# Balancing a 4x4 matrix per token: product and sum as one scan, and the sums copied by ScalarE

### What does this kernel compute?

```python
def sinkhorn_log(logits, num_iters=50, tau=0.1):
    Z = logits / tau                       # one 4x4 matrix per token
    def step(carry, _):
        u, v = carry
        u = -jax.nn.logsumexp(Z + v[..., None, :], axis=-1)
        v = -jax.nn.logsumexp(Z + u[..., :, None], axis=-2)
        return ((u, v), None)
    (u, v), _ = jax.lax.scan(step, (u0, v0), None, length=num_iters)
    return jnp.exp(Z + u[..., :, None] + v[..., None, :])

H_res = (1.0 - g) * I + g * sinkhorn_log(H_res_logits)
x_pre = jnp.einsum('btnc,btn->btc', x_streams, softmax(H_pre_logits))
y = x_pre @ W_branch
x_mixed = jnp.einsum('btij,btjc->btic', H_res, x_streams)
out = x_mixed + jnp.einsum('btc,btn->btnc', y, softmax(H_post_logits))
```

### What was edited?

K is held twice in PSUM, once by rows and once by columns, each value behind a zero, 64 elements for both tiles. A scan (state = factor x state + term) runs over the pairs: on the zero the state is multiplied by one factor, on the K by the next. The first factor of a pair is the other side's sum, the second is the reciprocal of the sum before it; a zero factor starts each group anew. So the state at the end of a group is the weighted sum times the other side's last sum. After each scan ScalarE copies its eight ends, spread over four, into the first factors of the other scan, and DVE writes 24 reciprocals into the second factors. The additional common factor is taken out in logarithms behind each round. The diagonals for x_pre and the scaling of the branch move from ScalarE to GpSimd; ScalarE takes x_pre and the branch out of PSUM between copies of the first round, behind turns 6, 8, 12 and 14. Left out below are the constants for these turns and the names of semaphores.

```diff
--- before.py
+++ after.py
@@ -298,6 +300,7 @@
         h2T = hring[:, 2:6].rearrange("p a (b t) -> p (a b) t", t=TM)
         prod = dt_sb[:, 12:14]
         preT = dt_sb[:, 12].rearrange("p (q c) -> p q c", q=MT)
+        branch_sb = dt_sb[:, 13].rearrange("p (q c) -> p q c", q=MT)
         sq_out = hring[:, 0:2].rearrange("p a t -> p (a t)")
         yp = hring[:, 2:6].rearrange("p (q a) t -> p q (a t)", q=MT)
 
@@ -306,6 +309,20 @@
         xres = u_sb[:, 0:4].rearrange("p (q a) t -> p q (a t)", q=MT)
         Tb = xc_sb[:, 8, 0:MT * S * S]
         Kb, Zb = (ps[6 + i][:, 0:MT * S * S] for i in range(2))
+
+        PAIRS = 2 * MT * S * S
+        kernels = [ps[6 + i][:, PAIRS:2 * PAIRS] for i in range(2)]
+        sums = [xc_sb[:, 11, PAIRS * i:PAIRS * (i + 1)] for i in range(2)]
+        factors = [xc_sb[:, 11, PAIRS * (2 + i):PAIRS * (3 + i)] for i in range(2)]
+        row_values = kernels[0].rearrange("p (q i j e) -> p q i j e", q=MT, i=S, j=S)[:, :, :, :, 1]
+        col_values = kernels[1].rearrange("p (q j i e) -> p q i j e", q=MT, i=S, j=S)[:, :, :, :, 1]
+        ends = [t.rearrange("p (q i x) -> p q i x", q=MT, i=S)[:, :, :, 2 * S - 1] for t in sums]
+        def factor_view(side):
+            return factors[side].rearrange("p (q o j e) -> p q o j e", q=MT, o=S, j=S)
         Ub, Vb, Mb, Sb_, ub, vb, lnu, lnv = (xc_sb[:, 9, 8 * i:8 * i + MT * S] for i in range(8))
         Pb, Eb = (xc_sb[:, 9, 64 + 16 * i:64 + 16 * i + MT * 2 * S] for i in range(2))
         pm, psu = (xc_sb[:, 9, 96 + 4 * i:96 + 4 * i + MT * 2] for i in range(2))
@@ -1021,27 +1038,44 @@
                 second_squares(tt)
 
+            Zv = Zb.rearrange("p (q i j) -> p q i j", q=MT, i=S)
             requests = [[(rs1, rs0, ACT.Ln, 1.0), (rs1, rs1, ACT.Exp, -0.5)], [(Eb, Pb, ACT.Exp, 1.0)],
                         [(Tb, Kb, ACT.Exp, 1.0)], [(Sb_, Sb_, ACT.Ln, 1.0)],
-                        [(Tb, Kb, ACT.Exp, 1.0)], [(Sb_, Sb_, ACT.Ln, 1.0)], [(Kb, Zb, ACT.Exp, 1.0)]]
-            requests += [[(lnu, ub, ACT.Ln, 1.0), (lnv, vb, ACT.Ln, 1.0)], [(Kb, Zb, ACT.Exp, 1.0)]] * 3
+                        [(Tb, Kb, ACT.Exp, 1.0)], [(Sb_, Sb_, ACT.Ln, 1.0)], [(row_values, Zv, ACT.Exp, 1.0)]]
+            lnuv = [t.rearrange("p (q i) -> p q i", q=MT) for t in (lnu, lnv)]
+            requests += [[(lnuv[0], ends[0], ACT.Ln, 1.0), (lnuv[1], ends[1], ACT.Ln, 1.0)], [(row_values, Zv, ACT.Exp, 1.0)]] * 3
             first_turn = 6
-            def branch():
-                for tt in range(MT):
-                    for j in range(S):
-                        ins = act.activation(diag[:, S * tt + j, :], idn[:], ACT.Copy, scale=Hall[:, tt, S * S + j:S * S + j + 1])
-                    ins.then_inc(s["pre_diag"], 1)
-                for tt in range(MT):
-                    act.wait_ge(s["pre_turned"], tt + 1)
-                    act.activation(preT[:, tt], ps[4 + tt][:, 0:C], ACT.Copy).then_inc(s["pre_ev"], 1)
-                for tt in range(MT):
-                    act.wait_ge(s["branch_mm"], tt + 1)
-                    for i in range(S):
-                        w = S * S + S + i
-                        ins = act.activation(yp[:, tt, i * C:(i + 1) * C], ps[2 + tt][:, 0:C], ACT.Copy, scale=Hall[:, tt, w:w + 1])
-                    ins.then_inc(s["y_scaled"], 1)
+            chained = [0]
+            def copy_ends(side):
+                chained[0] += 1
+                act.wait_ge(s["chain_done"], chained[0])
+                ends_in = ends[side].rearrange("p q (o j) -> p q o j", o=1).to_broadcast([P, MT, S, S])
+                act.activation(factor_view(side)[:, :, :, :, 0], ends_in, ACT.Copy).then_inc(s["chain_copied"], 1)
+            def take_pre(tt):
+                act.wait_ge(s["pre_turned"], tt + 1)
+                act.activation(preT[:, tt], ps[4 + tt][:, 0:C], ACT.Copy).then_inc(s["pre_ev"], 1)
+            def take_branch(tt):
+                act.wait_ge(s["branch_mm"], tt + 1)
+                act.activation(branch_sb[:, tt], ps[2 + tt][:, 0:C], ACT.Copy).then_inc(s["branch_ev"], 1)
+            def copies(r):
+                act.activation(col_values, Zv, ACT.Exp).then_inc(s["kernel_turned"], 1)
+                turns = ITERS - 1 - 2 * REFRESH if r == 2 else REFRESH
+                for turn in range(turns):
+                    copy_ends(0)
+                    if turn < turns - 1:
+                        copy_ends(1)
+                    if r == 0 and turn in TAKE_PRE:
+                        take_pre(TAKE_PRE.index(turn))
+                    if r == 0 and turn in TAKE_BRANCH:
+                        take_branch(TAKE_BRANCH.index(turn))
 
             for k, request in enumerate(requests):
                 act.wait_ge(s["ask"], k + 1)
@@ -1051,8 +1085,8 @@
                         own.link(ins)
                     else:
                         ins.then_inc(s["answer"], 1)
-                if k == first_turn:
-                    branch()
+                if k in (first_turn, first_turn + 2, first_turn + 4):
+                    copies((k - first_turn) // 2)
 
             act.wait_ge(s["ask"], len(requests) + 1)
             for i in range(ON_PE * S):
@@ -1135,6 +1169,11 @@
 
             for kt in range(SIDE_OUT[-1] + 1, KD):
                 low_out_w(kt)
+            pool.wait_ge(s["ask"], PRE_ASK)
+            for tt in range(MT):
+                for j in range(S):
+                    ins = pool.tensor_scalar(diag[:, S * tt + j, :], idn[:], Hall[:, tt, S * S + j:S * S + j + 1], None, ALU.mult)
+                ins.then_inc(s["pre_diag"], 1)
             pool.wait_ge(s["h2_done"], MT)
             pool.wait_ge(s["ask"], BALANCE_ASK)
             for part in range(5):
@@ -1145,7 +1184,11 @@
                     g = rows[:, 3, i * C:(i + 1) * C].rearrange("p (o c) -> p o c", o=1).to_broadcast([P, S, C])
                     pool.tensor_tensor(gated[tt][:, i].rearrange("p (j c) -> p j c", j=S), h2[:, tt].rearrange("p (j c) -> p j c", j=S), g, ALU.mult)
             for tt in range(MT):
-                pool.wait_ge(s["y_scaled"], tt + 1)
+                pool.wait_ge(s["branch_ev"], tt + 1)
+                for i in range(S):
+                    w, cols = S * S + S + i, slice(i * C, (i + 1) * C)
+                    ins = pool.tensor_scalar(yp[:, tt, cols], branch_sb[:, tt], Hall[:, tt, w:w + 1], None, ALU.mult)
+                own.link(ins)
                 own.link(pool.tensor_tensor(yp[:, tt], yp[:, tt], rows[:, 3], ALU.mult))
                 pool.tensor_tensor(x1[:, tt], x1[:, tt], yp[:, tt], ALU.add).then_inc(s["x1_done"], 1)
 
@@ -1443,6 +1486,10 @@
             def red_i(dst, a, op):
                 return dve.tensor_reduce(flat(dst), a.rearrange("p (q i j) -> p q j i", i=S, j=S), AX, op)
 
+            for k in kernels:
+                own.mark(dve.memset(k[:, 0:PAIRS:2], 0.0))
+            for f in factors:
+                own.mark(dve.memset(f[:, 1:PAIRS:2 * S], 0.0))
             dve.wait_ge(s["ffn_in"], 16 * 3)
             dve.wait_ge(s["ssq2_done"], 2 * MT)
             dve.wait_ge(s["dve_own"], own.n)
@@ -1476,43 +1523,53 @@
             own.link(dve.scalar_tensor_tensor(Vb, Sb_, -1.0, Mb, ALU.mult, ALU.subtract))
             ask(tt_i(Zb, Zb, Vb, ALU.add))
 
-            def halves(t):
-                n = t.shape[1] // 2
-                return [t[:, 0:n], t[:, n:2 * n]]
-            Kh, Th, Sh, uh, vh = [halves(t) for t in (Kb, Tb, Sb_, ub, vb)]
-            def balance(last):
-                steps = [lambda a: tt_i(Th[a], Kh[a], vh[a], ALU.mult),
-                         lambda a: red_j(Sh[a], Th[a], ALU.add),
-                         lambda a: dve.reciprocal(uh[a], Sh[a]),
-                         lambda a: tt_j(Th[a], Kh[a], uh[a], ALU.mult),
-                         lambda a: red_i(Sh[a], Th[a], ALU.add),
-                         lambda a: dve.reciprocal(vh[a], Sh[a])]
-                for k, step in enumerate(steps):
-                    for a in range(2):
-                        dve.wait_ge(s["dve_own"], own.n - 1)
-                        ins = step(a)
-                        if last and k == len(steps) - 1 and a:
-                            last(ins)
-                        else:
-                            own.mark(ins)
+            chained = [0]
+            def chain(side):
+                return dve.tensor_tensor_scan(sums[side], factors[1 - side], kernels[side], 0.0, ALU.mult, ALU.add)
+            def invert(side):
+                ends_in = ends[side].rearrange("p q (o j) -> p q o j", o=1)[:, :, :, 0:S - 1].to_broadcast([P, MT, S, S - 1])
+                return dve.reciprocal(factor_view(side)[:, :, :, 1:S, 1], ends_in)
+            def balance(first, last):
+                for side in range(2):
+                    dve.wait_ge(s["dve_own"], own.n)
+                    if not (first and side == 0):
+                        dve.wait_ge(s["chain_copied"], chained[0])
+                    if side == 1 and first:
```

(31 more changed lines are left out.)

### What did one profiled run look like?

One profiled execution on the slowest core, in us unless ns is written; L12 is line 12 of the kernel. 1 busy time (PEld: TensorE's weight loads), 2 busy tenths in 40 slices (PEclk: granted clock), 3 DMA queues, 4 the chain that ended last, 5 costly groups with the idle time before them and its releaser, 6 DMA issues. The chain is left out here.

```text
span 608.0 us, 6788 instructions; the slowest of 8 cores (597.5 to 608.0 us)
## 1 busy us (share of the span) xinstructions
PE 472.5 (78%) x1984; PEld 312.6 (51%) x1984; DVE 513.9 (85%) x1142; ACT 355.9 (59%) x590; POOL 419.6 (69%) x189
## 2 busy tenths in 40 slices
PE   2489999998599977994898996787969999440037
PEld 0367778875466655652555653345434458430026
DVE  4788774543999999988899999999997976799996
ACT  2323333336889899789887898898753432520003
POOL 0636786313999999995898997998898630199500
PEclk9999999998799998997999997999997888565558
DMA  7999522102553452287358688676445310000001
GB/s 220 335 328 295 168 82 101 38 1 54 156 91 93 94 108 65 84 226 209 80 154 214 159 239 175 193 185 174 94 106 129 111 36 0 1 1 1 1 2 69
DMA packets 25624, 74.02 MB, mean 122 GB/s; under 512 B 4067, under 2 KB 4707, under 8 KB 24564
## 3 DMA queue, kind: packets, MB, share of 16 engines
q1 hardware_dynamic: 25588, 73.59, 45.0%
HBM read 72.50 MB, written 1.08 MB: 121 GB/s over the span
## 5 line engine op out<-in xcount | busy, mean ns | idle before, releaser
L1132 POOL TENSOR_TENSOR vy<-u_sb,bbc 128x1024 f32<-128x1024 f32 x128 | 301.2, 2390 | 53.0 <-DVE hring L1291 26.0
L1291 DVE TENSOR_TENSOR_SCAN hring<-bank_pair,vy 128x512 f32<-128x512 f32 x256 | 291.0, 1200 | 14.2 <-ACT bank_pair L924 7.3
L924 ACT ACTIVATE bank_pair<-dt_sb,alog 128x512 f32<-128x512 f32 x256 | 176.1, 689 | 56.2 <-DVE hring L1291 54.5
L588 PE MATMUL bank<-tmp,idn 128*128 128x512 f32 x220 | 109.3, 621 | 2.9 <-DVE zth L1308 2.2
L574 PE MATMUL bank<-idn,hring 128*128 128x128 f32 x512 | 73.0, 289 | 46.0 <-DVE hring L1291 45.9
L574 PEld LDWEIGHTS bank<-idn,hring 128*128 128x128 f32 x512 | 60.5, 147 | 80.3 <-DVE hring L1291 73.6
L462 PE MATMUL bank<-hT_part,w_parts 128*128 128x512 f32 x384 | 93.5, 399 | 5.1 <-POOL hT_part L1074 4.2
L462 PEld LDWEIGHTS bank<-hT_part,w_parts 128*128 128x128 f32 x384 | 72.3, 191 | 23.4 <-POOL hT_part L1074 5.8
L884 ACT ACTIVATE tmp<-bank,ccm 128x512 f32<-128x512 f32 x110 | 74.2, 675 | 3.5 <-PE bank L574 3.5
L1067 POOL TENSOR_TENSOR w_parts<-wring,w_parts 128x1024 fp32r<-128x1024 f32 x16 | 39.3, 2465 | 28.0 <-ACT w_parts L783 18.5
L588 PEld LDWEIGHTS bank<-tmp,idn 128*128 128x128 f32 x220 | 39.5, 200 | 32.5 <-issue 26.5
(11 more groups left out here) (197 smaller groups left out, 606.7 us busy)
## 6 DMA issues: line engine op xcount, KB each, us to landing
wring<-in_w_in SPq DMA_DIRECT2D x32, 512.0 KB, 3.8
wring<-in_w_mod SPq DMA_DIRECT2D x32, 512.0 KB, 6.1
bbc<-b_rows SPq DMA_DIRECT2D x63, 256.0 KB, 5.8
dt_sb<-in_w_mod_cols SPq DMA_DIRECT2D x8, 1024.0 KB, 14.8
wring<-in_w_out SPq DMA_DIRECT2D x14, 512.0 KB, 4.7
vy<-in_x SPq DMA_DIRECT2D x4, 512.0 KB, 7.4
u_sb<-in_x SPq DMA_DIRECT2D x1, 1024.0 KB, 14.4
xc_sb<-in_w_out SPq DMA_DIRECT2D x2, 512.0 KB, 9.5
```

Source lines behind the costliest of these rows:

```text
L588: pe.matmul(ps[2 + tt][:], idn[:], weighed(step, tt), start=(n == 0), stop=(n == N - 1 or step == PE_SUMS - 1)).then_inc(s["acc_done"], 1)
L924: act.activation(ps[6 + i % 2][:], dt_sb[:, kt, :], ACT.Exp, scale=alog[:, kt, n:n + 1]).then_inc(s["da_ready"], 1)
L1132: pool.tensor_tensor(vy[:, i % VR:i % VR + 2], u_sb[:, kt % UR:kt % UR + 2], b, ALU.mult).then_inc(s["v_ready"], 1)
L1291: dve.tensor_tensor_scan(hring[:, i % HR], ps[6 + i % 2][:], vslot(i), 0.0, ALU.mult, ALU.add).then_inc(s["scan_done"], 1)
```

### How fast was the old version?

| | before |
|---|---|
| median of 3 runs | 609.97 us (607.91 to 622.08) |
| profiled execution | 609.79 us |
| its span, slowest core | 608.0 us |
| DVE busy | 513.9 us (85%) |
| PE busy | 472.5 us (78%) |
| POOL busy | 419.6 us (69%) |
| ACT busy | 355.9 us (59%) |
| the chain that ended last, DVE's share | 13% |

### What did the forecast say?

One serial chain on DVE, balancing, was taken to set the end where the change acts. From 610.0 us, 5.1 saved over 49 turns against 0.4, 0.6 and 0.2 added gave net -3.9: 606.0 us, range 600 to 611.

### Did it help?

Change in run time: +0.89%.

| | before | after |
|---|---|---|
| median | 609.58 us (607.91 to 622.08, 8 runs) | 615.39 us (612.96 to 632.93, 8 runs) |
| ratio after to before | 1 | 1.0089, 95% interval 1.0058 to 1.0120 |
| DVE instructions, busy | 1142, 513.9 us | 757, 510.3 us |
| ACT's first to its last K (start to start) | 66.0 us | 71.4 us, on core 0 and on core 4 |

The kernel is slower by 0.9%, some 5.4 us (0.0089 x 609.6). Executions that cores at a lower granted clock made longer are left out of the ratio and of the times in the experiments; the profiled one of after is of this kind (0.885 on four cores, 0.91 on the others), but the stage of balancing lasts the same on both kinds of core (last line of the table), so it is read from the slowest one.

A forecast was written before the change was run, and what follows sets the result against it.

The forecast's parts named there:

- a turn would take 1.15 us, against 1.26, and save 5.1 us over 49: Balancing on DVE: two serial sides of 0.575 us replace twelve small operations, saving 0.105 us in each of 49 turns.
- the hand-over from ScalarE back to DVE: Balancing, from the end of ACT's copy to the next scan: 0.03 us, the same as the other way.
- the copy of 32 elements within SBUF: ACT's copy in each side of balancing: estimated at 0.235 us, from 0.22 us on 16 elements.
- the reciprocal (0.17 us plus a hand-over) hides beside the copy: DVE's reciprocal in each side of balancing runs beside ACT's copy and adds nothing to the 0.575 us.
- 1.2 us would be added on the path: Memsets before the stage 0.4 us, a memset and a subtraction in each of three rounds 0.6, four ACT evictions 0.2.
- The four evictions between the copies: Larger ACT evictions in balancing, nearly fitting into ACT's free 0.34 us: 0.2 us added.
- the work moved to GpSimd, put at some 7 us, costs nothing: Diagonals and branch scaling join GpSimd's queue, which ended near 571 us, and still finish ahead of the last turns.
- The rival: Balancing: scan or copy carries 0.07 us more fixed time, a turn is 1.29 us, kernel about 613; no own chance given.

### Why was the prediction wrong?

**The main cause.** The new round is one serial chain, and a side of it takes 0.68 us where half a turn of the old took 0.63. The chain is the scan (0.287), a hand-over (0.03), ScalarE's copy (0.258) and 0.10 us to the next scan. Of these 0.10 us, 0.07 are the cost of a second wait ahead of the scan, which the trace shows as an instruction of its own of 0.02 us with idle time around it: with reciprocal and copy counting one semaphore, and the reciprocal cut to six elements so that it is out of the way, the scan started 0.03 us behind the copy and a side took 0.61 us. Balancing, from the first to the last time that ScalarE makes K, then took 65.6 us, against 71.4 in the changed kernel and 66.0 in the old one. Right behind the copy stands a second limit, the reciprocal of 24 elements (0.304 us): with the single wait alone a side took 0.66 us, and the kernel was still 0.7% slower than before (1.0034 to 1.0109).

**That a turn would take 1.15 us, against 1.26, and save 5.1 us over 49.** This is the step that failed. A turn took 1.36 us and the turns lost 3.8 us, a miss of 8.9. By terms: the hand-over from ScalarE back to DVE was put at 0.03 us and was 0.10, 95 times, 6.7 us; the copy of 32 elements within SBUF was put at 0.235 and was 0.258, 2.2 us; the scan at 0.28 and was 0.287, 0.7 us. The 3 sides that need no copy give 0.9 back. The sum is 8.7. Outside it lie one side that paused 0.37 us for a reason that stays open, and the old turns, which took 62.0 us where the forecast had 61.5. (By its own rows the forecast's difference was 0.11 us a turn and 5.4 us, not 0.105 and 5.1; this changes nothing in the outcome.) The 0.03 us came from places where DVE had one wait, and the diff puts two in front of every scan.

**That the reciprocal (0.17 us plus a hand-over) hides beside the copy.** It was taken from a reciprocal of 4 elements, and the new one has 24, at 0.304 us. By 0.192 us for 6 and 0.304 for 24 it costs 6.2 ns an element, where a multiply-add over the same 24 elements and views took 0.183 us in all. It did not set the time of this kernel: cut to six elements, alone, it left a side at 0.68 us. But it would have stopped the gain at 0.66 even with the wait mended. The profile's chain of waits misleads here: it gave 5% of the span to the reciprocal (L1535) and does not list the copy (L1055), as the reciprocal's record ended last, 0.04 us behind the copy's:

```profile
DVE 12%; PE 12%; POOL 2%; issue 2%; ACT 1%; DVEq 0%
PE bank L690 6%; DVE xc_sb L1530 5%; DVE xc_sb L1535 5%; POOL vy L1166 2%; PE bank L783 1%; PE bank L729 1%; DVE hring L1334 1%; PE bank L591 1%; PE bank_pair L759 1%; PE bank L734 1%; ACT xc_sb L1083 0%; ACT bank_pair L941 0%; PE bank L754 0%; DVE vy L1343 0%; DVE xc_sb L1567 0%
```

**That 1.2 us would be added on the path.** Of this about 0.8 came: 0.2 us before the stage (the first small operation of balancing starts 0.60 us behind the start of the last logits, where it was 0.38), 0.5 at the ends of the rounds, 0.1 at their starts. The four evictions between the copies cost nothing; the one at 549.22 us lay wholly in ScalarE's free time. Not foreseen was 0.9 us of one of the added subtractions, eight elements wide, held up by GpSimd: 0.87, 0.37 and 0.17 us in the three rounds. With one of its inputs in PSUM it took 0.167 us in all three, and the stage was 0.9 us shorter.

**That the work moved to GpSimd, put at some 7 us, costs nothing.** Nearly right, with a margin that was smaller than thought. The moved operations take 12.2 us (eight of 0.60 and eight of 0.92), and GpSimd's queue ends at 580.2 us instead of 571.5; that is still before the last turns, which end at 598.8, and the time from the last K to the end is 12.8 us in both kernels. But of the 0.9 us by which GpSimd held up the small subtraction, 0.2 fell beside one of the moved operations, at 574.5 us, where the old queue was empty.

**The rival** that was named, 0.07 us more of fixed time for scan or copy and 613 us, has the right size and the wrong place: scan and copy took 0.03 us more than estimated, together, and the 0.07 us were in the wait between them.

### What carries over to other kernels?

In a serial chain of operations of 0.2 to 0.3 us the hand-over is a term of its own and has to be priced by the waits that the code puts there: here 0.03 us with one wait, and with two 0.10 behind the producer whose wait stands second. Where two producers feed one consumer, letting both count one semaphore makes it one wait. Price an operation at its own size and kind (a reciprocal costs by element), and where two paths end within 0.04 us of each other shorten each before believing which one the chain of waits names.

### What did the runs show of the hardware?

- A second wait ahead of a DVE instruction costs 0.07 us, also when the other wait is long fulfilled. With the reciprocal cut to six elements it ended 0.17 us before the scan, and the gap from copy to scan was 0.10 us; with one wait for both it was 0.03. The wait that stands second in the code is an instruction of its own (0.02 us, with 0.03 ahead of it and 0.04 behind), and its producer pays: with the two waits swapped it stood in front of the reciprocal, which ends 0.04 us behind the copy, and a side took 0.05 us more. The Trainium skill, Perfetto Trace Analysis, section "Identifying Dependency Chains", says that an instruction that waits on several engines may get separate semaphore instructions in front of it; the trace agrees, with one ahead of 92 of the 98 scans, and the cost is read from the runs.
- The 8-element subtraction with both inputs in SBUF took 0.17 us alone and up to 2.16 us beside GpSimd (in the kernel with the multiply-add). Beside a tensor_tensor of GpSimd it ended where that operation ended; beside a tensor_scalar of 0.93 us it took 0.37 us and ended 0.43 before it. With one input in PSUM it took 0.167 us. A tensor_scalar of 24 elements within SBUF took 0.18 us alone and up to 2.29 us beside GpSimd, and the kernel with it 633.9 us. The reciprocal, with the same single input, stayed at 303 to 306 ns. The Trainium skill, SBUF — State Buffer, section "Who interferes with whom", has DVE and GpSimd share a pair of ports under an exclusive lock for a whole instruction: a DVE instruction with two SBUF inputs contends with a GpSimd instruction that reads SBUF, tensor_scalar can when it enters a two-port mode, and one with a single SBUF input outside such a mode does not. The traces agree beside GpSimd's tensor_tensor; beside its tensor_scalar the subtraction came free before the instruction ended.
- The scan costs 2.05 ns an element also at small size: 0.287 us for 64, 1.204 for 512, which leaves 0.156 fixed. This part of the estimate held.
